# A routing stack kept with its halves swapped, and the mask matmuls of a fused scan and expert layer moved

### What is the reference?

```python
x = x + layernorm(linear_recurrence(layernorm(x)))         # complex scan, W_in, gates, W_out
h = layernorm(x)                                           # 128-token batches, H = 256
scores = softmax(h @ gate_weight.T)                        # 64 entries, top 6 kept
flat = w_dense[:, inv_mapping]                             # (T, F=8, K=8)
scalar, soft = flat.sum(-1), softmax(where(flat == 0, -1e9, flat), -1)

def fused_linear(x, W, qa, qb, scale, w):                  # I = 176, K*R = 64
    b = einsum('tkr,khr->tkh', einsum('th,krh->tkr', x, qa), qb)
    return x @ W.T + scale * einsum('tkh,tk->th', b, w)

def expert(f, w):                                          # f = 0..7, w = soft[:, f]
    xe = h + w @ mask_up_W[f].T
    return fused_linear(silu(fused_linear(xe, gate...)) * fused_linear(xe, up...), down..., w)

y = sum_f scalar[:, f] * expert(f, soft[:, f]) + shared_expert(h)
x = x + layernorm(y)
```

### What does the change do?

The stack is stored four times over 128 partitions instead of twice: for pairs (0,1), (1,0), (2,3), (3,2), from one more copy of the time-major stack and two more turns of four transposes. Block 0 reads its pair's stack in partitions 0 to 63, block 1 in 64 to 127, and their mask matmuls (64 rows) stand in the low-rank cluster. Block 2's masks, the low-rank masks and the selecting matmuls (`srep`, `wrep`) read all 128 partitions, with zeros in the rows of the other pair. The masks themselves are stored as `mask_main` (256 columns, both halves of the partitions) and `mask_rest` (448 columns), the columns of the weights are reordered to suit, and chunks are 512 and 448 columns wide instead of 480 twice. Two of eight filler matmuls around the stack's transposes are dropped. The host lays out the weights accordingly, and the launch sets a smaller DMA scratch.

```diff
-GU = 2 * (2 * P + 2 * IR) + 2 * P
-UP0 = 2 * P + 2 * IR
-LR0 = 2 * UP0
-CHUNK = GU // 2
+MAIN, REST = 4 * P, 4 * IR + 2 * P
+GU = MAIN + REST
+CUTS = ((0, MAIN), (MAIN, GU))
+REST0 = MAIN
+LR0 = MAIN + 4 * IR
...
-        mask_w = sb("mask_w", [P, 2, GU], F32R)
+        mask_main, mask_rest = sb("mask_main", [P, PAIRS, 2 * P], F32R), sb("mask_rest", [P, PAIRS, REST], F32R)
...
-        stack = sb("stack", [P, 2, TOK], F32R)
+        stack = sb("stack", [P, PAIRS, TOK], F32R)
...
-                p, c = divmod(n, 2)
-                inside = [s for s in SEGMENTS if c * CHUNK <= s[0] < (c + 1) * CHUNK]
+                p, rest = divmod(n, 2)
                 for k in range(KH):
                     j = n * KH + k
                     pe.wait_ge(mask_chunk_in[j % NMASK], 16 * (j // NMASK + 1))
                     weights = mask_raw[j % NMASK]
-                    for at, width, e in inside:
-                        at -= c * CHUNK
-                        last = mm(bank_y[n % 2][:, at:at + width], mask_l[:, k, p // 2, e, :], weights[:, at:at + width],
-                                  (k, at) == (0, 0), k == KH - 1)
+                    for e in range(2):
+                        if rest:
+                            for at, width in ((0, IR), (4 * IR, 64)):
+                                gate_up_of = lambda v: v[:, at:at + 4 * width].rearrange("p (u e c) -> p u e c", u=2, e=2)[:, :, e, :]
+                                last = mm(gate_up_of(bank_y[1][0:64, :]), mask_l[:, k, p, e, :], gate_up_of(weights),
+                                          (k, e, at) == (0, 0, 0), k == KH - 1)
+                        else:
+                            both = weights.rearrange("p (u e c) -> p u e c", u=2, e=2)[:, :, e, :]
+                            last = mm(bank_y[0][64 * e:64 * e + 64, 0:2 * P], mask_l[:, k, p, e, :], both, k == 0, k == KH - 1)
...
-            def stack_turn():
-                pe.wait_ge(stm_ready, 1)
-                pe.wait_ge(flat_read, 2)
-                for c, o in enumerate((bank_a, bank_b)):
-                    for s in range(SUB):
-                        last = turn_to(o[:, s * P:(s + 1) * P],
-                                       stack_tm[:, s, 2 * c:2 * c + 2, :].rearrange("p a c -> p (a c)"))
-                    last.then_inc(st_full, 1)
+            def stack_turn(i):
+                o = (bank_a, bank_b)[i % 2]
+                h, swapped = divmod(i, 2)
+                pe.wait_ge(stm_ready, 1 + swapped)
+                if i < 2:
+                    pe.wait_ge(flat_read, 2)
+                else:
+                    pe.wait_ge(st_copied, i - 1)
+                for s in range(SUB):
+                    last = turn_to(o[:, s * P:(s + 1) * P],
+                                   stack_tm[:, s, h, swapped:swapped + 2, :].rearrange("p a c -> p (a c)"))
+                last.then_inc(st_full, 1)
+
+            def stack_at(p, half):
+                return stack[:, 2 * (p // 2) + (p + half) % 2, :]
...
-            def base(p):
-                return 64 * (p % 2), p // 2
+            def columns(weights, j, up):
+                if j == 2:
+                    return weights[:, REST0 + up * 2 * IR:REST0 + (up + 1) * 2 * IR]
+                return weights[:, (2 * up + j) * P:(2 * up + j + 1) * P]
+
+            def low_rank_columns(weights, up, begin=0):
+                return weights[:, LR0 - begin + up * P:LR0 - begin + (up + 1) * P]
 
             def srep(q):
                 p, j = divmod(q, 3)
-                o, c = base(p)
                 if j == 0:
                     pe.wait_ge(wrep_taken, p + 1)
                 else:
                     pe.wait_ge(srep_taken, q)
-                mm(bank_r[0:WIDTH[j], :], select[o:o + 64, P + COL[j]:P + COL[j] + WIDTH[j]], stack[o:o + 64, c, :],
+                mm(bank_r[0:WIDTH[j], :], select[:, P + COL[j]:P + COL[j] + WIDTH[j]], stack_at(p, 0),
                    True, True).then_inc(srep_full, 1)
 
             def in_mm(q, up):
 
                 p, j = divmod(q, 3)
-                o, c = base(p)
-                m = WIDTH[j]
-                cols = slice(up * UP0 + COL[j], up * UP0 + COL[j] + m)
-                out = pair_bank[j][up][0:m, :]
+                out = pair_bank[j][up][0:WIDTH[j], :]
 
                 if j == 0 and not up:
                     pe.wait_ge(lru_done, p + 1)
                 elif j != 1 or p:
                     pe.wait_ge(hid_done if up else silu_done, 3 + q - (0, 2, 1)[j])
-                mm(out, mask_w[o:o + 64, c, cols], stack[o:o + 64, c, :], True, False).then_inc(mask_added, 1)
+                if q == 1 and not up:
+                    pe.wait_ge(st_copied, PAIRS)
                 for k in range(KH):
-                    split3n(out, gu_hi[p][:, k, cols], gu_lo[p][:, k, cols], k, False)
+                    hi, lo = columns(gu_hi[p][:, k, :], j, up), columns(gu_lo[p][:, k, :], j, up)
+                    first = mm(out, hi, x2_hi[:, k, :], k == 0, False)
+                    if k == 0:
+                        first.then_inc(dense_begun, 1)
+                    mm(out, hi, x2_lo[:, k, :], False, False)
+                    mm(out, lo, x2_16[:, k, :], False, False)
 
             def low_rank_mm(qs, up):
 
                 p = qs[0] // 3
                 pe.wait_ge(lru_low if up else lrg_low, p + 1)
-                pe.wait_ge(mask_added, 6 * p + (2 + 2 * up if len(qs) == 2 else 5 + up))
+                pe.wait_ge(dense_begun, 6 * p + (2 + 2 * up if len(qs) == 2 else 5 + up))
                 hi, lo = (lru_hi, lru_lo) if up else (lrg_hi, lrg_lo)
+                for q in qs:
+                    j = q % 3
+                    rows = (slice(0, 64), slice(64, P), slice(0, P))[j]
+                    mask = mask_rest[:, p, 2 * IR * up:2 * IR * (up + 1)] if j == 2 else mask_main[rows, p, P * up:P * (up + 1)]
+                    mm(pair_bank[j][up][0:WIDTH[j], :], mask, stack_at(p, j % 2)[rows, :], False, False)
...
             def low_rank_mask(p, up):
 
-                o, c = base(p)
-                cols = slice(LR0 + up * P, LR0 + (up + 1) * P)
-                mm((bank_d, bank_g)[up][:, :], mask_w[o:o + 64, c, cols], stack[o:o + 64, c, :], False, True)\
+                mm((bank_d, bank_g)[up][:, :], low_rank_columns(mask_rest[:, p, :], up, REST0), stack_at(p, 0), False, True)\
                     .then_inc(lru_full if up else lrg_full, 1)
 
             def wrep(p):
-                o, c = base(p)
                 wait(pe, srep_taken, 3 * p)
-                mm(bank_r[:, :], select[o:o + 64, 0:P], stack[o:o + 64, c, :], True, True).then_inc(wrep_full, 1)
+                mm(bank_r[:, :], select[:, 0:P], stack_at(p, 0), True, True).then_inc(wrep_full, 1)
...
-            stack_turn()
-            stay_busy(4)
+            stack_turn(0)
+            stack_turn(1)
+            stay_busy(2)
             first_low_rank_mask()
             shared_down(0)
+            stack_turn(2)
+            stack_turn(3)
...
-                dve.memset(stack_tm[:, :, :, 52:64], 0.0)
-                st_v = stack_tm.rearrange("p s a c -> p (s a) c")
-                sv = soft.rearrange("p (g k) -> p g k", k=2 * K)
-                cv = scal[:].rearrange("p (g k) -> p g k", k=2)
-                dve.tensor_copy(st_v[:, :, 48:50].bitcast(F32R), cv)
-                dve.tensor_copy(st_v[:, :, 32:48].bitcast(F32R), sv)
-                link(dve.tensor_copy(st_v[:, :, 0:16].bitcast(F32R), sv))
-                tt(st_v[:, :, 50:52], cv, st_v[:, :, 48:50], ALU.subtract)
-                tt(st_v[:, :, 16:32], sv, st_v[:, :, 0:16], ALU.subtract).then_inc(stm_ready, 1)
+                st_a = stack_tm.rearrange("p s h a c -> p (s h) a c")
+                dve.memset(st_a[:, :, 0:2, 52:64], 0.0)
+                st_v = st_a[:, :, 0:2, :]
+                sv = soft.rearrange("p (g a k) -> p g a k", a=2, k=2 * K)
+                cv = scal[:].rearrange("p (g a k) -> p g a k", a=2, k=2)
+                dve.tensor_copy(st_v[:, :, :, 48:50].bitcast(F32R), cv)
+                dve.tensor_copy(st_v[:, :, :, 32:48].bitcast(F32R), sv)
+                link(dve.tensor_copy(st_v[:, :, :, 0:16].bitcast(F32R), sv))
+                tt(st_v[:, :, :, 50:52], cv, st_v[:, :, :, 48:50], ALU.subtract)
+                tt(st_v[:, :, :, 16:32], sv, st_v[:, :, :, 0:16], ALU.subtract).then_inc(stm_ready, 1)
+                dve.wait_ge(stm_ready, 1)
+                dve.tensor_copy(st_a[:, :, 2, :], st_a[:, :, 0, :]).then_inc(stm_ready, 1)
...
-                fn(mask_t[n % 2][o + 32:o + 48, :], bank_y[n % 2][o + 32:o + 48, 0:CHUNK], ACT.Copy)
-                fn(mask_w[o:o + 48, p // 2, c * CHUNK:(c + 1) * CHUNK], bank_y[n % 2][o:o + 48, 0:CHUNK], ACT.Copy)\
-                    .then_inc(mask_done, 1)
+                cols = mask_t[n % 2].shape[-1]
+                for o in (0, 64)[:2 - n % 2]:
+                    low_rows = slice(o + 32, o + 48)
+                    fn(mask_t[n % 2][low_rows, :], bank_y[n % 2][low_rows, 0:cols], ACT.Copy)
```

(91 more changed lines are left out.)

### What does the profiler show before the change?

One profiled execution on the slowest core, in us unless ns is written; L12 is line 12 of the kernel. 1 busy time (PEld: TensorE's weight loads), 2 busy tenths in 40 slices (PEclk: granted clock), 3 DMA queues, 4 the chain that ended last, 5 costly groups with the idle time before them and its releaser, 6 DMA issues. The chain is left out here.

```text
span 282.5 us, 3122 instructions; the slowest of 8 cores (281.5 to 282.5 us)
## 1 busy us (share of the span) xinstructions
PE 225.0 (80%) x1049; PEld 146.5 (52%) x1049; DVE 170.8 (60%) x350; ACT 123.8 (44%) x208; POOL 144.9 (51%) x130
## 2 busy tenths in 40 slices
PE   0699720991699960499788999999999999999990
PEld 0643220571696760335355566575557565755680
DVE  0749978999998999999787512710321033103135
ACT  1337667807539850501269572450635064202110
POOL 1230232786944197677685484784467446510312
PEclk9999965697557996569999999999999999999997
DMA  5978000013022440103307126250361030000002
GB/s 124 299 228 225 2 0 0 1 28 113 0 76 65 140 97 1 35 2 75 95 0 156 43 56 180 73 125 0 88 147 51 0 91 0 0 0 2 0 0 74
DMA packets 13905, 19.03 MB, mean 67 GB/s; under 512 B 2241, under 2 KB 12098, under 8 KB 13890
## 3 DMA queue, kind: packets, MB, share of 16 engines
q1 hardware_dynamic: 13170, 18.70, 24.1%
q10 hardware_dynamic: 720, 0.13, 0.3%
HBM read 18.31 MB, written 0.52 MB: 67 GB/s over the span
## 5 line engine op out<-in xcount | busy, mean ns | idle before, releaser
L1052 DVE TENSOR_TENSOR tmp<-tmp,bank_r 128x512 f32<-128x512 f32 (+1 forms) x12 | 8.2, 687 | 44.6 <-ACT tmp L1229 32.5
L388 PE MATMUL bank_yy<-late 128*128 128x128 f32 (+2 forms) x192 | 27.1, 310 | 9.5 <-issue 9.5
L1523 POOL TENSOR_TENSOR hid_lo<-tmp,hid_hi 128x512 fp32r<-128x512 f32 (+1 forms) x15 | 20.5, 1376 | 25.9 <-ACT hid_hi L1229 25.7
L388 PEld LDWEIGHTS bank_yy<-late 128*128 128x128 f32 x192 | 26.9, 227 | 11.2 <-issue 11.2
L1523 POOL TENSOR_TENSOR raw<-raw,gu_hi 128x480 f32<-128x480 f32 x16 | 20.4, 1297 | 11.2 <-ACT gu_hi L1229 11.2
L1229 ACT ACTIVATE hid_hi<-tmp 128x512 fp32r<-128x512 f32 (+1 forms) x15 | 9.3, 632 | 23.0 <-DVE tmp L1060 22.9
L406 PE MATMUL bank_yy<-ident,late 128*128 128x128 f32 x32 | 7.1, 394 | 13.6 <-DVE late L795 13.6
L388 PE MATMUL bank_u<-idle_w 128*128 128x512 f16 x59 | 16.5, 429 | 1.5 <-POOL rs L1523 1.5
L1229 ACT ACTIVATE late<-bank_yy 16x480 f32<-16x480 f32 (+1 forms) x12 | 8.6, 713 | 18.2 <-POOL mask_w L1523 16.9
L1523 POOL TENSOR_TENSOR var_eps<-mv,powers 128x2 f32<-128x2 f32 (+1 forms) x10 | 3.3, 330 | 25.0 <-DVE mv L783 25.0
L1074 DVE TENSOR_TENSOR lr_d<-bank_d,wrep 128x512 f32<-128x512 f32 x4 | 2.8, 692 | 20.8 <-PE bank_d L388 20.8
(11 more groups left out here) (321 smaller groups left out, 714.3 us busy)
## 6 DMA issues: line engine op xcount, KB each, us to landing
late<-in_w_gu SPq DMA_DIRECT2D x16, 240.0 KB, 2.9
raw<-in_w_gu SPq DMA_DIRECT2D x16, 240.0 KB, 3.2
late<-in_x SPq DMA_DIRECT2D x4, 512.0 KB, 6.9
raw<-in_w_down SPq DMA_DIRECT2D x4, 256.0 KB, 3.8
raw<-in_w_qb SPq DMA_DIRECT2D x4, 224.0 KB, 2.8
raw<-in_s_qb SPq DMA_DIRECT2D x4, 224.0 KB, 3.4
raw<-in_w_sgu SPq DMA_DIRECT2D x4, 176.0 KB, 4.8
raw<-in_w_dqa SPq DMA_DIRECT2D x4, 160.0 KB, 2.7
```

Source lines behind the costliest of these rows:

```text
L388: return nc.tensor.matmul(out, lhs, rhs, start=start, stop=stop, skip_group_check=True)
L1052: tt(t[0:m, :], t[0:m, :], bank_r[0:m, :], ALU.mult).then_inc(srep_taken, 1)
L1523: return nc.gpsimd.tensor_tensor(out, a, b_, op)
```

### What were the times without the change?

| | before |
|---|---|
| time, median of 3 runs (range) | 285.76 us (285.28 to 286.38) |
| span of the profiled execution, which is one of these runs | 282.5 us |
| TensorE busy / weight loads | 225.0 us (80%) / 146.5 us (52%) |
| VectorE / ScalarE / GpSimd busy | 170.8 / 123.8 / 144.9 us |
| 60 to 110 us: TensorE, VectorE busy, granted clock | 35.30 and 48.38 of 50 us, 0.78 |
| 110 to 164 us: TensorE, VectorE busy, granted clock | 42.79 and 44.63 of 54 us, 0.86 |
| 164 to 270 us (the four pairs): TensorE, VectorE, GpSimd busy, clock | 105.91, 26.98 and 56.50 of 106 us, 1.00 |
| chain of waits that ended last | PE 39%, DVE 2%, ACT 1%, POOL 1% of the span |

### What happened to the run time?

Faster: a run takes 3.5% less time than it did.

The changed kernel takes 275.79 us (median of 4 runs) against 285.52 us before (4 runs). The ratio is 0.9648, with a 95% interval of 0.9613 to 0.9682, so about 10.0 us less.

The account below looks back on a forecast made before the run. TensorE was taken to bound the four expert pairs: 9.9 us from islands plus 1.8 from paired masks, less 0.7 and 1.1, nets 9.9; less 1.0 for preparation and waits, 285.8 minus 8.9 is 276.9 us, range 274.6 to 280.2.

Parts of the forecast that it names:

- TensorE bounds the pairs and its saving comes off the end: From 164 to 270 us, four expert pairs: TensorE busy 105.91 of 106 us, so its saving shortens the kernel almost whole.
- Some 31 islands go: Before each pair about ten runs of 64-row matmuls (eight in the last), after it two; some 31 go, 9.9 us.
- An island costs 0.32 us, in all 9.9 us: Around a lone 64-row matmul on TensorE four steps take 1.24 us instead of 0.92; some 31 such losses go.
- The selecting matmul beside a cluster takes a step of its own: 0.7 us lost in three pairs: In three pairs the selecting matmul that ran beside a low-rank cluster now takes its own step, costing 0.7 us.
- Sixteen masks take eight steps: 1.8 us: Masks of blocks 0 and 1, moved into the clusters, run side by side in 8 steps instead of 16, saving 1.8 us.
- Eight more transposes: 1.1 us: Eight more transposes on TensorE, at the price of the first eight, cost 1.1 us.
- 1.0 us taken off for the preparation and for new waits on GpSimd: ScalarE's mask copies ahead of the pairs, and TensorE meeting GpSimd's unready low parts in them, together cost 1.0 us.

### Why was the prediction right in its sum, and where its terms were off?

The main cause of the 10.0 us is that TensorE no longer changes from 128-row to 64-row matmuls and back 31 times. Those runs were mask and selecting matmuls, which read the stack. Shown by the kernel before with only these widened to 128 rows, which took 275.45 us against 275.49 for the whole change (0.9666 and 0.9648 of the kernel before, each timed beside it), and by the reverse pair: in the changed kernel with the masks of blocks 0 and 1 back in front of their dense matmuls, 64-row ones gave 91.4 us or more over the pairs and 128-row ones 87.1, at the same number of instructions. Below, an island is a run of 64-row matmuls between 128-row ones; a cluster is the low-rank matmuls of two experts, 64 rows each in opposite halves of the partitions, issued alternately; the pair stretch goes from the first selecting matmul to the low-rank output in the last pair.

- **TensorE bounds the pairs and its saving comes off the end.** Right. Over the pair stretch cores took 95.43 us before and 85.8 us after, at a granted clock of 1.00 in both.
- **Some 31 islands go.** Right: the timeline has 39 runs of 64 rows before and 8 after. The Trainium skill, "TensorEngine Tiling (Array Packing)", section Key Properties, says that changing the tiling mode, not just the tile, drains TensorE. By that rule the change of rows should cost and two halves side by side should not, and these traces agree: 0.33 to 0.39 us around each island, none between alternating halves of a cluster.
- **An island costs 0.32 us, in all 9.9 us.** This step missed: mis-sized. The price was read at one island whose weights had 96 columns. Around a mask with 128 columns four steps took 1.32 us with 64 rows and 0.93 with 128, so 0.39 us, and most islands are of that kind. Over the pair stretch, 9.7 us measured plus 2.1 us of waits, minus 1.8 for the paired masks, leaves 9.9 us for 27 islands, 0.37 each. The kernel before with its reads widened gives the same: 8.1 us less on core 0 plus 1.8 us of waits, over 27. With 0.3 us for the one ahead of the stretch and 1.0 us for the three behind it, all 31 are worth about 11.2 us.
- **The selecting matmul beside a cluster takes a step of its own: 0.7 us lost in three pairs.** This step missed: it cost nothing. From the dense matmul ahead to the first one behind the cluster the kernel before took 1.44 us, and 1.45 us with only its reads widened. Beside the selecting matmul the cluster had one matmul left over that ran alone, so taking it out makes the cluster one step shorter.
- **Sixteen masks take eight steps: 1.8 us.** Consistent. The masks of a cluster start within 0.01 us of each other, and putting the 16 in front as 128-row matmuls cost 1.3 us with the waits 0.4 us shorter.
- **Eight more transposes: 1.1 us.** Nearly right. Between the first mask matmul and the first selecting one of the pairs the changed kernel took 3.92 us, and the kernel before, widened but with eight transposes, 2.94 us: 1.0 us. Against the kernel before itself (3.23 us) the rise was only 0.7 us, as an island went in the same place.
- **1.0 us taken off for the preparation and for new waits on GpSimd.** Too low for the waits. They alone cost 2.1 us: TensorE ran into the low parts (GpSimd makes them of the split values) of the low-rank weights twice (0.64 and 0.87 us) and of the hidden values once (0.57 us). With the wait for the low-rank weights moved to the start of the pair that uses them the kernel took 273.24 us, with 1.5 us less over the pairs, which shows the first two to be real loss; the third was not tried. The preparation ahead of the pairs is not resolved: the medians of the cores differ by 0.6 us, with ranges of 1.4 and 3.4 us.

The misses partly cancel: 2.1 us more saved than forecast (1.3 in the islands, 0.7 in the selecting matmuls, 0.1 in the transposes) and 1.1 us more lost in waits. So the forecast of 276.9 us stands beside 275.49 with less right in it than the sum suggests, and part of the agreement is luck. Of the change itself, the swapped second copy of the stack buys the pairing, which is worth little net: without pairing, without extra transposes and with the old layout, the widened kernel is as fast. The pairing shortens the pair stretch by 1.4 us, from 87.2 to 85.8, and the transposes ahead of it take 1.0 us back. Wide reads need zeros in the other pair's rows to give the right sums, and that is what the separate masks per pair provide.

### What carries over to other kernels?

Count the runs of 64-row matmuls, not the matmuls: here a 64-row matmul alone among 128-row ones cost a full step and 0.3 to 0.4 us more, so pad it with zero rows, or gather those of opposite halves into one run. Matmuls of 96 rows cost nothing extra here and need no padding. Before setting a price on a matmul that ran beside another, count the steps of its run with and without it: an odd one out leaves a step half empty. Measure the price of such a change at more than one shape, by the distance of starts across it. And when an engine that bounds a stage gets 10% faster, follow each of its waits on the others: here three waits appeared where there had been none, and one that covered more than it needed hid 1.5 us.

### What did the runs show of the hardware that was not expected?

- The price of a change of rows differs with the shape: 0.33 us around a 64-row matmul with 96 weight columns (1.24 against 0.91 us for four steps), 0.39 us with 128 columns (1.32 against 0.93). Why was not tried.
- Only the 64-row matmuls cost a change. Between 128-row and 96-row matmuls the starts stayed 0.12 us apart, as among 128-row ones (215.36, 215.48 and 215.72, 215.84 in the kernel before).
- A matmul beside a cluster of alternating halves was not free: with the selecting matmul beside it the stretch around the cluster took 1.44 us, with it ahead of the cluster and 128 rows wide 1.45 us.
- A wait of TensorE costs more than its idle time: after waits shown as 0.34, 0.37 and 0.63 us the starts were 0.57, 0.64 and 0.87 us later than usual, restart included.
- TensorE lost 10 us of busy time before the pairs (35.30 to 25.35 us between 60 and 110 us, where the masks are made), and the start of the pairs did not come earlier. VectorE was 97% busy there; that it sets the start was not tried.
